# Second attention's projections one slot forward, first MLP's weights split at the end of the first attention, products up without the wait for all residual sums

**Profile.** One profiled execution on the slowest core, in us unless ns is written; L12 is line 12 of the kernel. 1 busy time (PEld: TensorE's weight loads), 2 busy tenths in 40 slices (PEclk: granted clock), 3 DMA queues, 4 the chain that ended last, 5 costly groups with the idle time before them and its releaser, 6 DMA issues.

```text
span 840.9 us, 18486 instructions
## 1 busy us (share of the span) xinstructions
PE 761.4 (91%) x6570; PEld 614.5 (73%) x6570; DVE 518.4 (62%) x1548; ACT 434.7 (52%) x1421; POOL 128.8 (15%) x231
## 2 busy tenths in 40 slices
PE   5898989889898977799969999999999999997998
PEld 4675756667575744699958787878787878675998
DVE  5457686776677676475326757575757576474551
ACT  2246565554646555554336656565646465454442
POOL 9101010111011010242220101010101010100221
PEclk9589999999999998799979999999999999799999
DMA  5615402011010100100040304030303030400001
GB/s 98 155 28 125 79 9 37 13 25 20 18 23 15 32 7 1 39 1 2 2 76 9 69 10 67 12 66 12 66 16 64 14 64 8 68 2 1 21 20 38
DMA packets 39163, 30.06 MB, mean 36 GB/s; under 512 B 12678, under 2 KB 37026, under 8 KB 39072
## 3 DMA queue, kind: packets, MB, share of 16 engines
q1 hardware_dynamic: 36130, 26.61, 16.7%
q0 software_dynamic: 2048, 1.89, 1.2%
q10 hardware_dynamic: 894, 0.37, 0.4%
HBM read 8.77 MB, written 1.57 MB: 12 GB/s over the span
## 4 chain that ended last, share of the span: by engine, by line
PE 78%; DVE 11%; issue 4%; ACT 3%; DMA 2%; SPq 1%; POOL 1%; ACTq 0%; DVEq 0%; POOLq 0%
PE bank L1300 11%; PE bank L1386 8%; PE bank L540 7%; PE bank L520 7%; PE bank L1327 5%; PE bank L1307 5%; PE bank L1170 5%; PE bank L1001 4%; PE bank L977 4%; PE bank L1346 4%; PE bank L1102 3%; DVE Pb L722 3%; PE bank L1442 3%; PE bank L1028 2%; DVE nmax L701 2%
## 5 line engine op out<-in xcount | busy, mean ns | idle before, releaser
L711 ACT ACTIVATE Pb<-bank,nmax 128x256 f32<-128x256 f32 (+1 forms) x432 | 192.0, 452 | 83.0 <-DVE nmax L701 80.4
L701 DVE TENSOR_REDUCE nmax<-bank 128x2 f32<-128x392 f32 (+2 forms) x240 | 138.9, 579 | 53.3 <-PE bank L1300 37.2
L722 DVE TENSOR_SCALAR Pb<-Pb,rsum 128x196 f32<-128x196 f32 (+2 forms) x432 | 136.6, 354 | 8.5
L741 ACT COPY area<-bank 98x392 f32<-98x392 f32 (+1 forms) x144 | 77.4, 539 | 91.5 <-PE bank L1307 75.1
L1300 PE MATMUL bank<-QK 80*128 80x256 f32 x384 | 109.1, 410 | 10.7 <-DMA QK<-rel_dense 8.5
L1300 PEld LDWEIGHTS bank<-QK 80*128 80x128 f32 x384 | 70.0, 200 | 32.1 <-issue 17.4
L711 ACT ACTIVATION_READ_ACCUMULATOR Pb<-bank,nmax 128x1 f32 x432 | 87.4, 202 | 0.0
L1001 PE MATMUL bank<-ident,Pb 128*98 128x128 f32 x384 | 63.7, 291 | 20.2 <-DVE Pb L722 20.2
L529 ACT ACTIVATE area<-bank,fc1b 128x256 f32<-128x256 f32 x96 | 45.1, 475 | 54.1 <-PE bank L520 46.1
L741 DVE COPY area<-bank 60x128 f32<-60x128 f32 (+2 forms) x96 | 43.3, 451 | 38.5 <-PE bank L1004 20.5
L1001 PEld LDWEIGHTS bank<-ident,Pb 128*98 128x98 f32 x384 | 41.6, 133 | 34.0 <-DVE Pb L722 28.9
(11 more groups left out here) (150 smaller groups left out, 1479.9 us busy)
## 6 DMA issues: line engine op xcount, KB each, us to landing
QK<-dense SPq DMA_DIRECT2D x32, 288.0 KB, 6.2
QK<-dense SPq DMA_DIRECT2D x48, 64.0 KB, 2.4
QK<-dense SPq DMA_DIRECT2D x92, 28.0 KB
QK<-rel_dense SPq DMA_DIRECT2D x32, 48.0 KB, 3.1
QK<-rel_dense POOLq DMA_DIRECT2D x32, 48.0 KB, 2.9
out<-x_all SPq DMA_DIRECT2D x8, 192.0 KB, 2.0
x_all<-in_x SPq DMA_DIRECT2D x1, 1152.0 KB, 7.6
QK<-in_c_hot SPq DMA_DIRECT2D x2, 384.0 KB, 4.7
```

Source lines behind the costliest of these rows:

```text
L701: nc.vector.tensor_reduce(nmax[0:sc.shape[0], u % 3, 0:sc.shape[1]], sc, AX.X, ALU.max, negate=True).then_inc(self.m_rdy, 1)
L711: nc.scalar.activation(Pb[u % 3][0:rows, t, 0:cols], sc[:, t, :], ACT.Exp, bias=nmax[0:rows, u % 3, t:t + 1], accum_out=esum[0:rows, u % 3 ...
L722: nc.vector.tensor_scalar(Pb[u % 3][0:rows, t, 0:keep], Pb[u % 3][0:rows, t, 0:keep], rsum[0:rows, u % 3, t:t + 1], None, ALU.mult).then_i ...
L741: copy(*self.pt_views(u)).then_inc(self.pt[self.pt_engine(u)], 1)
```

**Timings so far.**

| what | value |
|---|---|
| median of 3 runs | 840.53 us (839.22 to 841.15) |
| the profiled execution | 842.7 us, span 840.9 us |
| busy TensorE matmul / VectorE / ScalarE / GpSimd | 761.4 / 518.4 / 434.7 / 128.8 us |
| first attention, first MLP | up to about 342 us, from there to about 411 us |
| second attention, second MLP | up to about 772 us, from there to the end |

**Computes.**

```python
# block 1 (block 0 alike, with windows and exact gelu), x: (8, 256, 192) by tokens
xn = layernorm(x) * ln1_scale + ln1_offset
q, k, v = xn @ wq + bq, xn @ wk + bk, xn @ wv + bv          # 12 heads x 48
logits = q @ k.T / sqrt(48) + q @ Rh[:, row] + q @ Rw[:, column]
x2 = x + softmax(logits) @ v @ wo + bo
y = x2 + gelu((layernorm(x2) * ln2_scale + ln2_offset) @ w1 + b1) @ w2 + b2   # 192 -> 768 -> 192
```

**Patch.** The high part of the first MLP's weights moves into the last six head rows of the second QK buffer, which the first attention does not use. ScalarE makes it, and VectorE the low part, before the last value group of the first attention's last image. The load of the constant rows for this QK buffer waits until the first MLP's products up are done. In the second attention the transposes, xnT, projections, relative rows and values of the next image move one slot forward, xhat moves to slot 0, and the statistics to slot 10 of the image before. TensorE's wait for all residual sums moves from the start of each MLP to its first product down, and ScalarE waits for the value products alone.

```diff
@@ buffers
-        fc1s = [(fc1w[l][:], high[f"fc1_{l}"][:], fc1_low[l][:]) for l in range(2)]
...
-        QK = [sb(f"QK_{i}", [P, 2 * HEADS, T]) for i in range(2)]
+
+        QK = [sb("QK_0", [P, 2 * HEADS, T]), lent("QK_1", [P, 2 * HEADS, T])]
+        sb("QK_1_first", [P, 18, T])
+        fc1_high = [sb("fc1_0_high_there", [P, 2, MLP], F32R), high["fc1_1"]]
+        fc1s = [(fc1w[l][:], fc1_high[l][:], fc1_low[l][:]) for l in range(2)]
@@ class Mlp
             def pe_down(self, eng, n):
                 ybank = (O_BANK, S_BANK[2])[n.parity]
                 eng.wait_ge(self.g, n.at(NM, NM))
+                if number(n) == 0:
+                    stage_start(eng, 1 + 2 * self.l)
...
             def run(self, eng, which, between=None, following=None):
-                if which == "act" and self.l == 0:
-                    self.act_weights(eng)
                 if which == "dve":
                     self.norm.dve_stats(eng, Img(0, 1))
-                    if self.l == 0:
-                        self.low_weights(eng, nc.vector)
                     self.norm.dve_xhat(eng, Img(0, 1), self.xt[1], 1, 0)
@@ class Attention, run
+                if which == "dve" and self.STATS_SLOT is not None:
+                    self.dve_stats(eng, Img(0, 1))
                 for k in sorted(fronts):
-                    if started and k <= 2:
+                    if started and k <= self.XT_SLOT:
                         continue
...
                     if not has_next:
+                        if at_last:
+                            at_last(eng)
                         last = len(self.pv_after) - 1
@@ class Attention, pe_slot and act_slot alike
-                if u == 2 and ahead(self.NU - 1, 1):
+                if u == self.XT_SLOT and ahead(self.NU - 1, 1):
                     self.pe_transpose_x(eng, n.next())
@@ class Attention, dve_slot
-                if u == 1 and ahead(self.NU - 1, 1):
+                if u == self.XT_SLOT - 1 and ahead(self.NU - 1, 1):
                     self.dve_xhat(eng, n.next())
                 if u == self.VALUES_BEHIND and has_prev:
                     self.dve_back(eng, n.prev())
+                if u == self.STATS_SLOT and 2 * n.pair + n.par + 2 < B:
+                    self.dve_stats(eng, n.next().next())
@@ class Attention0
+            XT_SLOT = 2
+            STATS_SLOT = None
@@ class Attention1
+            XT_SLOT = 1
+            STATS_SLOT = 10
-            V_SLOT = 7
+            V_SLOT = 6
...
+                self.pe_fronts = {1: [self.pe_transpose_x], 2: each(self.pe_qk, (0, 1, 2)), 3: each(self.pe_qk, (3, 4)),
+                                  4: each(self.pe_qk, (5,)) + [self.pe_rel], 6: each(self.pe_v, (0,)),
+                                  7: each(self.pe_v, (1,))}
...
+                self.dve_fronts = {0: [self.dve_xhat], 1: [self.dve_xn], 2: each(self.dve_k, (0, 1, 2)),
+                                   3: each(self.dve_k, (3, 4)), 4: each(self.dve_k, (5,)), 5: [self.dve_rel],
+                                   6: each(self.dve_v, (0,)), 7: each(self.dve_v, (1,))}
+
+            def run_pool(self, eng, following, after_front):
+                self.norm.pool_rstd(eng, Img(0, 1))
+                self.pool_front(eng, Img(0, 0))
+                after_front(eng)
+
+                def step(n, has_prev, has_next):
+                    if has_next:
+                        self.pool_front(eng, n.next())
+                    else:
+                        following(eng)
+                    self.pool_xbias(eng, n)
+                    if 2 * n.pair + n.par + 2 < B:
+                        self.norm.pool_rstd(eng, n.next().next())
+                image_loop(eng, step)
@@ SyncE
             stage_start(sp, 1)
-            for dst, src in rows1:
+            for i, (dst, src) in enumerate(rows1):
+                if i:
+                    sp.wait_ge(m0.h, NM * B)
                 sp.dma_start(dst, src).then_inc(ld_rows1, 16)
@@ TensorE
-            stage_start(pe, 1)
             pe.wait_ge(ld_later, 16 * len(later))
...
-            stage_start(pe, 3)
             m1.run(pe, "pe")
@@ ScalarE
-            a0.run(act, "act", between={2: loaded, 3: load_tables, 4: load_obias, 7: scatter_first}, following=start_mlp0)
-            stage_start(act, 1)
+            a0.run(act, "act", at_last=m0.act_weights, between={2: loaded, 3: load_tables, 4: load_obias, 7: scatter_first}, following=start_mlp0)
+            act.wait_ge(a0.pv, 3 * B)
...
-            stage_start(act, 3)
+            act.wait_ge(a1.pv, NPAIR * B)
             m1.run(act, "act")
@@ VectorE
-            a0.run(dve, "dve", None, {1: scale_loaded, 2: tables, 6: zeros_there}, late={2: dve_products},
+            a0.run(dve, "dve", at_last=lambda e: m0.low_weights(e, nc.vector), between= {1: scale_loaded, 2: tables, 6: zeros_there}, late={2: dve_products},
                    following=start_mlp0)
```

More of the change, by code:

```diff
@@ L801, in dve_back, with run @@
                                         ALU.add).then_inc(self.done, 1)
-            def run(self, eng, which, meanwhile=None, between={}, started=False, before_v=None, late={},
+            def run(self, eng, which, meanwhile=None, between={}, started=False, before_v=None, late={}, at_last=None,
                     following=None):
@@ L1534, in setup @@
                 self.xl = sem("a1_xl")
[L1535 to L1540, removed]
@@ L1541, in setup @@
-                self.dve_fronts = {0: [self.dve_stats], 1: [self.dve_xhat], 2: [self.dve_xn], 3: each(self.dve_k, (0, 1, 2)),
-                                   4: each(self.dve_k, (3, 4)), 5: each(self.dve_k, (5,)), 6: [self.dve_rel],
-                                   7: each(self.dve_v, (0,)), 8: each(self.dve_v, (1,))}
+                self.pe_fronts = {1: [self.pe_transpose_x], 2: each(self.pe_qk, (0, 1, 2)), 3: each(self.pe_qk, (3, 4)),
+                                  4: each(self.pe_qk, (5,)) + [self.pe_rel], 6: each(self.pe_v, (0,)),
+                                  7: each(self.pe_v, (1,))}
@@ new lines, in setup @@
+                self.act_fronts = {1: [self.act_xn], 2: each(self.act_q, (0, 1, 2)), 3: each(self.act_q, (3, 4)),
+                                   4: each(self.act_q, (5,)), 5: [self.act_rel], 6: each(self.act_v, (0,)),
+                                   7: each(self.act_v, (1,))}
+                self.dve_fronts = {0: [self.dve_xhat], 1: [self.dve_xn], 2: each(self.dve_k, (0, 1, 2)),
+                                   3: each(self.dve_k, (3, 4)), 4: each(self.dve_k, (5,)), 5: [self.dve_rel],
+                                   6: each(self.dve_v, (0,)), 7: each(self.dve_v, (1,))}
@@ L1716, in _ @@
                 nc.gpsimd.memset(v[:, :, :, D1:64], 0.0).then_inc(prep_pool, 1)
-            a1.run_pool(pool, following=lambda e: m1.norm.pool_rstd(e, Img(0, 0)), started=True,
+            a1.run_pool(pool, following=lambda e: m1.norm.pool_rstd(e, Img(0, 0)),
                         after_front=lambda e: m1.low_weights(e, nc.gpsimd))
```

**Estimate beforehand.** TensorE was taken to bound the kernel wherever the change acts, so only its stalls count. The sum was written 840.5 - 2.5 - 0.6 - 1.5 + 2.0 = about 837.7; predicted 837.5 us, range 834.8 to 840.0.

**Effect.** The kernel now needs 0.87% less time.

| what | before | after |
|---|---|---|
| median (first 12 runs of each) | 841.71 us (839.14 to 845.24) | 835.05 us (831.87 to 837.84) |
| ratio of after to before | | 0.9913, 95% interval 0.9889 to 0.9937 |
| span of the profiled execution | 840.9 us | 834.7 us |
| busy TensorE matmul / VectorE / ScalarE / GpSimd | 761.4 / 518.4 / 434.7 / 128.8 us | 763.9 / 513.8 / 431.4 / 128.0 us |

The ratio, applied to the 840.53 us of before, is 7.3 us less (5.3 to 9.3 us); 3 us less were forecast. The 835.05 us itself lies just inside the stated range (834.8 to 840.0), but the gain is more than twice the forecast one. The matmuls' busy time did not fall, so what went is time in which TensorE waited.

The account below looks back on a forecast made before the run.

Parts of the forecast that it names:

- the landing of the next image's scattered relative rows: Second attention: projections a slot earlier should remove two of three waits for scattered relative-position rows, about -1.5 us.
- the two short waits that named the DMA: Second attention: waits for scattered relative rows, 1.7 us together, expected to go; the first image's 6.8 us stays.
- The new dependence: Second attention, slot 1: normalized image waits for VectorE's residual sum; estimated 0.3 us stall in each of seven images, +2 us.
- the strongest way to a slower kernel: Second attention: VectorE falls behind some 1 us per image, 7 us in all, kernel 842.5 us; slower by over 0.2%: 0.06.
- The two terms: Second attention: removed waits for scattered rows, -1.5 us, and the normalized image's new wait for the residual sum, +2.0 us.
- The forecast's four terms: First MLP's weight wait -2.5, second MLP's sum wait -0.6, second attention's scatter waits -1.5, its new stall +2.0 us.
- The MLPs' part: Starts of both MLPs: waits for low weights (-2.5 us) and for the last residual sum (-0.6 us) go.
- the earlier split of the first MLP's weights: Start of first MLP: product up follows the output projection directly, without its 2.6 us wait for low weights; about -2.5 us.
- TensorE's later wait for all residual sums: Start of second MLP: the 0.7 us wait for the last sum goes, -0.6 us.

**Why the prediction was right in its direction and wrong in its size.**

**The main cause: the landing of the next image's scattered relative rows, whose removal was put at 1.5 us, was worth about 5 us.** This is the term of the forecast that failed. In the second attention the first scores of the next image need its relative rows in SBUF. Before, TensorE stood before these scores in nearly every image, 0.4 to 1.4 us each. Measured as what one repeated interval between transposes takes above its length without a stall, the sum over the images was 4.8 to 5.5 us, 5.3 us in the mean, in five traces with the second attention in its old order of work. In five with the new order, everything a slot forward, it was zero four times and 1.2 us once. Leaving the transfers out for six of the eight images, with the compute order of before, brought the sum to 0.8 us and took 4.3 us off the median (2.8 us by the ratio 0.9967, 0.9942 to 0.9991).

The traces record each landing, and these records settle it. In 31 of the 32 stalls of those five traces with the old order the scores start 0.25 us after the last landing of their relative rows, in the other one 0.34 us after it.

The prediction took the two short waits that named the DMA, 1.7 us, and left out a row of the same list. Both rows of the kernel before, for the same instruction:

```profile
PE bank L1300 <- DMA QK<-rel_dense: 8.5, 3, 6.8
...
PE bank L1300 <- ACT Pb L711: 2.2, 4, 0.8
```

Two short waits of the first row and four of the second make six, one for each image with a stall. Even together they are 3.9 us, where the intervals of this trace show 5.4 us. The chain of the kernel before shows what was wrong with the second name:

```profile
553.82 1.01 PE bank L1327 x8
554.84 0.88 PE bank L1412 x5
...
556.03 1.03 ACT Pb L711 x4
557.07 0.01 issue
557.08 1.10 PE bank L1300 x4
```

The exponentials at 556.03 us end just ahead of the scores at 557.08, so they are named. But these scores take over the bank of head 9 (counted from 0), and its exponentials ran from 550.90 to 551.9 us. What they still wait for are the transfers. SyncE's issues in the timeline of the kernel before (start, us, queue, transfer):

```profile
551.03 2.53 SPq L1500 DMA_DIRECT2D QK<-rel_dense  x4
```

And the time from issue to landing of these and GpSimd's four in the same image, first by the list of transfers (count, KB, median us), then over all eight:

```profile
QK<-rel_dense SPq DMA_DIRECT2D x4, 48.0 KB, 3.1
QK<-rel_dense POOLq DMA_DIRECT2D x4, 48.0 KB, 2.9
```

```profile
DMA to landing us min/median/max: 2.8/3.0/3.9
```

The last issue starts at 552.95 us and is the one that took 3.9 us: it landed at 556.83 us, and the scores start at 557.08. After the change the same four issues run from 509.93 to 512.46 us in an image whose next scores start at 517.01 us, and the last landing is at 516.38 us. The margin is not wide: the landings themselves took longer, 3.9 us in the median of SyncE's against 3.1 us before, for a reason that was not tested. In one trace of the kernel with the second attention's part alone, with 4.2 us, three images still waited 1.2 us in sum. Moving the fronts but leaving the value projections in their slots also removed the stall (833.05 us, ratio 0.9899), so ScalarE's copy of the values was not what held it. The Trainium skill, page "DMA: Bandwidth & Descriptors", section "Anatomy of one DMA — SWDGE (gpsimd) path", puts the fixed part of one transfer at about 2.0 us, mostly its completion. The trace does not contradict it: GpSimd's transfers, the ones on this path, took 2.9 us from issue to landing in the kernel before.

**The new dependence, put at +2.0 us, cost 1.0 us.** The mechanism was right: the normalized image comes after the residual sum, and the first projection starts 2.5 us after the output projection. TensorE has 2.3 us of other work there, which leaves 0.2 us; the forecast had 0.3 us per image with semaphores, and that was too much. The waits for the low part of the normalized image sum to 1.1 us in six images after the change, and the period without a pause is 41.27 us against 41.13 us for the old order without the transfers, 0.14 us, 1.0 us in seven images. VectorE did not fall behind, as the strongest way to a slower kernel had it. The two terms together were forecast at +0.5 us and are -4.3 us. (The forecast's four terms, -2.5, -0.6, -1.5 and +2.0 us, bring 840.5 to 837.9 us and not to the 837.7 us written there.)

**The MLPs' part, put at -3.1 us, is worth at most about 1 us in the traces and nothing that the times can tell.** It is the earlier split of the first MLP's weights (-2.5 us) and TensorE's later wait for all residual sums (-0.6 us); alone it had a median of 842.59 us and a ratio of 0.9962 (0.9921 to 1.0003). The waits went as forecast: in the first MLP the second image's products up start 7.2 us after the output projection and not 10.4 us. Most of it was given back. The products up of the first image now run early, but the next image's normalization still begins with the last residual sum, and its chain sets the start:

```profile
346.13 0.57 DVE x_all L800
...
348.64 0.72 POOL lnrs L435
...
349.38 1.12 DVE xhat L449 x4
...
352.75 0.49 DVE xnT_low L237
...
353.28 6.58 PE bank L523 x30
```

And those products, 3.8 us long in all eight traces with the MLPs as before, took 6.6, 6.5 and 5.3 us in the three with the MLPs' part. Two windows tell why, the first of the whole change, the second of the kernel with the second attention's part alone (us, PE, PEld, DVE, ACT and POOL busy, PEclk, DMA share, GB/s):

```profile
352.60:359.40 6.80, 6.12 (x28) 6.12 (x29) 2.43 (x10) 2.27 (x5) 1.90 (x4) 0.50 0.00 1
```

```profile
345.10:348.50 3.40, 3.40 (x18) 3.40 (x17) 1.89 (x8) 1.69 (x5) 1.05 (x3) 0.50 0.65 108
```

The granted clock was 0.50 for 6.8 us. This stretch begins 0.7 us before the end of a pause, which, four transposes aside, lasts from the end of the first image's products (350.0 us) to 353.3 us. With the MLPs as before the half-clock stretch behind the wait for the weights lasts 3.4 us in all eight traces and falls on the first image's products; in the second trace of the whole change it also lasted 3.4 us, behind the pause. From output projection to last product down the first MLP took 69.5 us in all eight, and 69.3, 69.2 and 68.1 us with the change. That the pause causes the longer stretch is argued from three traces and was not tried. The Trainium skill, page "TensorE: Matmul & The Clock Gate", section "What's actually happening", says that the throttled state is the default and that activity releases it, which agrees in direction with half clock behind a pause. The second MLP gained 0.5 us where both versions had one half-clock stretch (67.5 against 67.0 us), near the forecast 0.6. But all three traces with the change have that stretch, and only four of the eight without; the other four took 65.9 or 66.0 us, so that the mean of the eight, 66.7 us, is below 67.0.

**What stays open.** 4.3 us from the attention and at most 1 us from the MLPs make at most 5.3 us, the lower end of the measured 5.3 to 9.3 us. The second attention's part alone measured 7.7 and 5.5 us by its two ratios. Run side by side on one chip, the kernel that only left transfers out had a median of 837.12 us and the one with the second attention's part alone 833.80 us, though the latter also pays the new wait; their intervals overlap (0.9942 to 0.9991 and 0.9910 to 0.9958). The remaining 2 us or so are not explained by a fixed cost in the traces. The second attention up to its seventh output projection took 324.4 us in the mean of five traces with the old order and 318.0 us in the mean of five with the new one, 6.4 us, of which some 4.3 us are the stalls less the new wait; of the rest, 1.2 us come from the single trace with a pause and 10 us at half clock in the last image's relative rows. Three more traces of the kernel before lacked the half clock there, and shorter pauses at that place stand in traces of either order, so it is neither shown to belong to the old order nor excluded.

**What to carry to other kernels.**

In a list of waits, add up all rows of the instruction that waits before pricing a fix, whatever releaser they name, and look whether the named one is needed at all: a DMA landing can stand under the name of a compute engine that happened to finish just before. Where the trace records landings, hold the last of them against the start of the instruction. The distance between two marks of a repeated period, compared over images with and without the suspected wait, gives its price more surely than a row of waits does. Removing a wait at the head of a stage is worth only what the next dependent chain leaves of it; follow the second item's chain before booking the first one's wait.

**What the runs showed of the hardware that was not expected.**

Executions of one kernel on one chip spread over 1% or more (before: 832.97 to 847.53 us in 29 runs), and their mean granted clock does not order them: in the other 19 runs of this kernel 0.972 went with 841.15 us and 0.959 with 837.32 us. The first attention, whose order is the same in all, ended its last output projection anywhere between 341.7 and 346.4 us in the eleven traces. The wait for the first image's scatter in the second attention, 5.7 to 7.0 us, came in all eleven with 13.7 to 17.1 us at 0.50 of the clock, which began while TensorE still waited (at 430.3 us in the first trace of before, where the wait ended at 433.2 us).
